# Top-2 expert layer on tokens sorted into 30 tiles of 128 slots, in place of every expert on every token

**Trace summary.** One profiled execution on the slowest core, in us unless ns is written; L12 is line 12 of the kernel. 1 busy time (PEld: TensorE's weight loads), 2 busy tenths in 40 slices (PEclk: granted clock), 3 DMA queues, 4 the chain that ended last, 5 costly groups with the idle time before them and its releaser, 6 DMA issues.

```text
span 287.2 us, 5568 instructions
## 1 busy us (share of the span) xinstructions
PE 218.9 (76%) x2037; PEld 159.0 (55%) x2037; DVE 225.3 (78%) x492; ACT 185.8 (65%) x325; POOL 139.1 (48%) x123
## 2 busy tenths in 40 slices
PE   2696949957869988998799547449898956886826
PEld 2375627735546656665577423337666845774715
DVE  0868968899999968998999997918878798577250
ACT  2258746976627948778688018649786968888202
POOL 1700156799980000998600013846977787347210
PEclk9979985989979979999999968855555795585577
DMA  6995333320005552002700000270000000000000
GB/s 184 323 275 158 99 95 92 86 63 14 3 1 153 73 71 36 0 2 69 98 0 3 0 7 2 83 88 2 2 1 8 2 21 7 0 21 0 3 18 18
DMA packets 13288, 15.68 MB, mean 55 GB/s; under 512 B 850, under 2 KB 8512, under 8 KB 13264
## 3 DMA queue, kind: packets, MB, share of 16 engines
q1 hardware_dynamic: 13264, 15.36, 22.5%
HBM read 9.72 MB, written 2.20 MB: 41 GB/s over the span
## 4 chain that ended last, share of the span: by engine, by line
DVE 23%; PE 21%; issue 8%; ACT 5%; POOL 3%; DMA 3%; SPq 1%; POOLq 0%; DVEq 0%; ACTq 0%
DVE area L1135 7%; PE bank L584 4%; PE bank L678 3%; DVE nm L1164 3%; DVE acc L1144 3%; PE bank L738 3%; DVE xn L975 3%; DMA w_raw<-q_scr 2%; POOL area L398 2%; ACT area L916 2%; ACT area L913 2%; DVE area L1247 1%; DVE area L1133 1%; DMA q_scr<-part 1%; DVE st L964 1%
## 5 line engine op out<-in xcount | busy, mean ns | idle before, releaser
L398 POOL TENSOR_TENSOR area<-area 128x512 f16<-128x512 f32 x47 | 55.6, 1201 | 32.5 <-ACT area L916 32.4
L1135 DVE SCALAR_TENSOR_TENSOR area<-area,sc 128x512 f16<-128x512 f32 x64 | 63.0, 1004 | 6.7 <-ACT area L828 6.1
L839 ACT ACTIVATE area<-bank,cols,sc 128x512 f32<-128x512 f32 x64 | 49.3, 774 | 28.4 <-PE bank L511 17.1
L526 PE MATMUL bank<-w_hi,area 128*128 128x128 f16 (+1 forms) x256 | 49.9, 228 | 8.4 <-DVE area L1135 8.1
L317 POOL TENSOR_TENSOR rstd<-vps,minus_half 128x4 f32<-128x4 f32 (+1 forms) x10 | 9.6, 962 | 95.4 <-DVE vps L969 95.2
L1164 DVE TENSOR_REDUCE nm<-bank 128x2 f32<-128x512 f32 x64 | 42.0, 683 | 13.3 <-PE bank L584 13.2
L527 PE MATMUL bank<-w_lo,area 128*128 128x128 f16 (+1 forms) x256 | 49.4, 228 | 0.0
L528 PE MATMUL bank<-w_hi,area 128*128 128x128 f16 (+1 forms) x256 | 49.4, 228 | 0.0
L913 ACT ACTIVATE area<-bank 128x512 f32<-128x512 f32 x64 | 39.1, 611 | 13.6 <-PE bank L678 11.1
L916 ACT ACTIVATE area<-bank 128x512 f16<-128x512 f32 x64 | 39.2, 613 | 0.0
L584 PE MATMUL bank<-k_st,w_raw 96*128 96x256 bf16 x128 | 30.3, 337 | 11.2 <-DVE nm L1164 7.5
(11 more groups left out here) (199 smaller groups left out, 441.9 us busy)
## 6 DMA issues: line engine op xcount, KB each, us to landing
k_st<-part SPq DMA_DIRECT2D x1, 3264.0 KB
w_raw<-in_L_ffn_W SPq DMA_DIRECT2D x1, 2048.0 KB, 9.3
k_st<-k_scr SPq DMA_DIRECT2D x12, 128.0 KB
w_raw<-q_scr SPq DMA_DIRECT2D x12, 128.0 KB, 4.4
k_scr<-part SPq DMA_DIRECT2D x1, 768.0 KB, 3.3
q_scr<-part SPq DMA_DIRECT2D x2, 384.0 KB, 2.9
ctx_sb<-in_ctx SPq DMA_DIRECT2D x1, 512.0 KB, 4.2
x_sb<-in_x SPq DMA_DIRECT2D x1, 512.0 KB, 5.4
```

The source lines that it names most:

```text
L398: nc.gpsimd.tensor_tensor(pT_lo[:, m % 6, :], pT[:, m % 4, :], pT_hi[:, m % 6, :], ALU.subtract).then_inc(g_plo, 1)
L526: mm(o, h_hi[:, par, c, tok], hi, start=(c == 0 and t == 0), stop=False)
L839: fn(h_raw[:, c, :], bank[:, c, :], ACT.Gelu, scale=col(DESC), bias=cols[:, bass.ds(R_B1 + e * FC + c, 1)]).then_inc(a_gelu, 1)
L1135: stt(h_lo[:, par, c, :], h_raw[:, c, :], col(SH), h_hi[:, par, c, :], ALU.mult, ALU.subtract).then_inc(v_hlo, 1)
```

**Starting point.**

| | us |
|---|---|
| three runs, median (lowest to highest) | 286.48 (284.83 to 290.13) |
| the profiled execution, its time and its span | 289.23, 287.2 |
| first expert product starts / last gated addition ends | 34.96 / 164.66 |
| first exponential of the second attention's pipeline, with its table load | 172.26 |
| busy, PE / DVE / ACT / POOL, of the span | 218.9 / 225.3 / 185.8 / 139.1 |
| granted clock of TensorE: mean; from 110 to 160; from 200 to 220 | 0.81; 1.00; 0.50 |
| VectorE busy from 110 to 160 | 47.95 of 50 |

**Reference program.**

```python
# x, ctx: (4, 256, 128) float32, so 1024 tokens of width 128
x = x + softmax(causal(layernorm(x) @ WQ @ (ctx @ WK).T / sqrt(128))) @ (ctx @ WV)     # one head
# expert layer: 8 experts, 128 -> 512 -> 128, the two best of each token
xt = layernorm(x);  logits = xt @ Wg.T;  top2, idx = top_k(logits, 2);  w = softmax(top2)
h = gelu(einsum('th,ehi->tei', xt, W1) + b1);  o = einsum('tei,eih->teh', h, W2) + b2
x = x + einsum('te,teh->th', gates(w, idx), o)
x = x + attention_16_heads_of_8(layernorm(x), ctx, ctx)      # Wq, Wk, Wv, Wo with biases
x = x + ffn_with_ternary_weights(layernorm(x))               # 128 -> 512 -> 128, relu
```

**Modification.** The router's choice is made first, for each half. Products with a triangular 0/1 matrix (`ranks`) count for each token how many before it chose the same expert; VectorE turns counts into a slot of each token's two choices (`place`), so that the choices of a half lie sorted by expert in 15 tiles of 128 slots, each tile of one expert only, with its number in a register of each engine (`load_experts`). There are 30 such tiles in place of 16 steps of 512 tokens. For each tile VectorE compares a row of slot numbers with the slots of four token tiles and gets four 0/1 matrices of 128x128 float16 (`select`), eight products gather the tile's tokens with them (`arrange`), and ScalarE copies the result from the accumulators. Twelve products, four GELUs of 128x128, one high and one low part of 128x512 (`hidden`), twelve more products and one scaled addition of b2 (`leave`) follow. Each tile's output goes to memory; GpSimd reads the two rows of each token back by indirect transfers (`gather`), and VectorE weighs and adds them (`combine`). ScalarE makes all high parts of W2, GpSimd the low parts of five experts of W2 and of three of W1, VectorE the others; all W1 parts come before the first tile. The queries of the first half and the sixteen early score products with their maxima stand behind the last tile. The ternary weights are made in slots 2 to 7 of the last pipeline.

```diff
     PARTS_AT = {min(n for n in SLOTS if NG * b + NG - 1 in BESIDE[n]) + min(b, 2): b for b in range(1, B)}
-    EARLY = 2
+    TOPK = 2
+    TK = HT * TOPK + E - 1
+    NTILE = 2 * TK
+    TG = (TK + 1) // 2
+    RING_RAW = RING_H = 3
+    RING_O = 4
+    CHUNK = 4
+    NCHUNK = (TK + CHUNK - 1) // CHUNK
+    W1_SELF, W1_POOL, W2_POOL = 1, 3, 5
...
+        xs_all = sb("xs_all", [P, NT, 2 * D], F16)
+        o_sb = sb("o_sb", [P, RING_O, D])
+        gat = ctxT[:].rearrange("p (c t d) -> p c t d", c=TOPK, d=D)
+        lg = sb("lg", [P, 4, NT, E])
+        rt = sb("rt", [P, 5, NT])
+        chosen = sb("chosen", [P, 2, HT + 1, E], F16)
+        less = sb("less", [P, E, E * HT])
+        starts = sb("starts", [P, E])
+        base = sb("base", [P, HT, E])
+        spots = sb("spots", [P, TOPK, HT, E])
+        pos_w = sb("pos_w", [P, TOPK, HT])
...
-            sp.wait_ge(g_kpart, 1)
-            sp.dma_start(k_scr, part[:]).then_inc(d_kw, 16)
-            sp.wait_ge(d_kw, 16)
-            for t in range(TERMS):
+            def key_rows(t):
...
+
+            for K in range(NTILE):
+                h, k = divmod(K, TK)
+                sp.wait_ge(v_o, K + 1)
+                sp.dma_start(o_scr[h][k * P:(k + 1) * P, :], o_sb[:, K % RING_O, :]).then_inc(d_ow[K % RING_O], 16)
+                if K == 9:
+                    sp.wait_ge(g_kpart, 1)
+                    sp.dma_start(k_scr, part[:]).then_inc(d_kw, 16)
+                if K >= TK and K - TK < TERMS:
+                    sp.wait_ge(d_kw, 16)
+                    key_rows(K - TK)
...
-                own(nc.gpsimd.tensor_copy(w2_hi[:, sl, :], w2_raw[:, sl, :]))
-                nc.gpsimd.tensor_tensor(w2_lo[:, sl, :], w2_raw[:, sl, :], w2_hi[:, sl, :], ALU.subtract).then_inc(g_w2, 1)
-                if e == 1:
-                    pool.wait_ge(v_dlg, 1)
-                    nc.gpsimd.tensor_tensor(rt[:, 3], euler[:], rt[:, 2], ALU.pow).then_inc(g_elg, 1)
+            pool.wait_ge(a_w1hi, 1)
+            for e in range(W1_SELF, W1_SELF + W1_POOL):
+                low_of(w1_hi, w1_lo, w1_raw, col(SW1), slice(e, e + 1))
+                if e == W1_SELF + 1:
+                    power(3)
+
+            def select(K):
+                h, k = divmod(K, TK)
+                pool.wait_ge(v_rel, h + 1)
+                if K >= RING_SEL:
+                    pool.wait_ge(p_xT, group_of(K - RING_SEL) + 1)
+                for t in range(HT):
+                    ins = nc.gpsimd.tensor_scalar(sel[:, K % RING_SEL, t, :], lane[:], rel[:, h, t, k:k + 1], None, ALU.is_equal)
+                ins.then_inc(g_sel, 1)
...
+            def gather(h):
+                for i in range(RING_O):
...
+                for i in range(HT):
+                    t = h * HT + i
+                    for c in range(TOPK):
+                        nc.gpsimd.indirect_dma_start(gat[:, c, i, :], None, o_scr[h],
+                                                     bass.IndirectOffsetOnAxis(pos[:, c, t:t + 1], 0)).then_inc(d_og[h], 16)
...
+            selects(0, RING_SEL)
+            gate_power(0)
+            pool.wait_ge(a_w2hi, 1)
+            for e in range(W2_POOL):
+                low_of(w2_hi, w2_lo, w2_raw, col(SW2), slice(e * FC, (e + 1) * FC))
+            selects(RING_SEL, TK)
+            gate_power(1)
...
-
-            power(4)
-
...
+            power(4)
+            for i in range(2):
+                query_rest(0, i)
+            gather(1)
             residual(0)
             power(5)
...
-            for h in range(2):
+            def logits(h):
+                pe.wait_ge(v_xn, 3 + h)
+                tiles_T(xn, 2 + h, range(h * HT, (h + 1) * HT)).then_inc(p_x2T, 1)
+                pe.wait_ge(a_x2T, h + 1)
+                for i in range(HT):
+                    t = h * HT + i
+                    ins = mm(bank[:, 6 + h, i * E:(i + 1) * E], xnT[:, t * P:(t + 1) * P], cols[:, R_WG:R_WG + E], start=True, stop=True)
+                ins.then_inc(p_lg, 1)
+
+            def ranks(h):
+                pe.wait_ge(c_rank, 1)
+                pe.wait_ge(v_chosen, h + 1)
+                o = bank[:, 6 + h, 2 * HT * E:(3 * HT + 1) * E]
+                picks = chosen[:, h].rearrange("p t e -> p (t e)")
+                mm(o[:], before_f[:], picks, start=True, stop=False)
+                for s in range(1, HT + 1):
+                    n = min((HT + 1 - s) * E, HT * E)
+                    ins = mm(o[:, s * E:s * E + n], ones_f[:], picks[:, 0:n], start=False, stop=(s == HT))
+                ins.then_inc(p_rank, 1)
+
+            pe.wait_ge(a_p0T, 2)
+            pe.wait_ge(v_absw2, 1)
+            top_T(7, W2SUM, 1)
+            top_all(7, 1, 2)
+            logits(0)
+            ranks(0)
+            pe.wait_ge(v_topr, 2)
+            logits(1)
+            ranks(1)
+
+            def values_product(h):
+                pe.wait_ge(v_pos, h + 1)
                 for i in range(HT):
                     t = h * HT + i
                     ins = mm(bank[:, 6 + h, i * P:(i + 1) * P], ctxT[:, t * P:(t + 1) * P], w1a[:, 1, :], start=True, stop=True)
                 ins.then_inc(p_v1, 1)
...
+            def arrange(G):
+                h, g = divmod(G, TG)
+                if g == 0:
+                    pe.wait_ge(a_xhi, h + 1)
+                    pe.wait_ge(v_xlo, h + 1)
+                pe.wait_ge(a_xT, G - 1) if G >= 2 else pe.wait_ge(a_x2T, G + 1)
+                o = bank[:, 2 + G % 2, :]
+                at = 0
+                for k in group_slots(G):
+                    K = h * TK + k
+                    pe.wait_ge(v_sel, selected(K, True)) if vector_selects(K) else pe.wait_ge(g_sel, selected(K, False))
+                    for s in range(2):
+                        for t in range(HT):
+                            ins = mm(o[:, at * P:(at + 1) * P], xs_all[:, h * HT + t, s * D:(s + 1) * D], sel[:, K % RING_SEL, t, :],
+                                     start=(at == 0 and t == 0), stop=(k == group_slots(G)[-1] and s == 1 and t == HT - 1))
+                        at += 1
+                ins.then_inc(p_xT, 1)
+
+            def inner(K, e):
+                h, k = divmod(K, TK)
+                G = h * TG + k // 2
+                pe.wait_ge(a_xT, G + 1)
+                if K >= 2:
+                    pe.wait_ge(a_gelu, FC * (K - 1))
+                x = xT[:, 2 * (G % 2) + k % 2, :]
                 for c in range(FC):
-                    inner(h, e + 1, c)
-                    outer(h, e, par, c, first)
-                    if beside:
-                        beside(c)
-
-            def b2_products(c):
-                if c == 1:
-                    pe.wait_ge(v_gate, 1)
-                    pe.wait_ge(v_v1, 2)
-                    tr(bank[0:NT * E, 7, 0:P], lg[:, 4].rearrange("p t e -> p (t e)"), ident[:]).then_inc(p_gT, 1)
-                if c == 3:
-                    pe.wait_ge(d_b2, 16 * NT)
-                    pe.wait_ge(a_gT, 1)
-                    for half in range(2):
-                        r = slice(half * HT * E, (half + 1) * HT * E)
-                        mm(bank[:, 6 + half, :], gateT[r, :], b2_diag[r].rearrange("r t d -> r (t d)"), start=True,
-                           stop=True).then_inc(p_b2, 1)
+                    w = slice(c * P, (c + 1) * P)
+                    hi = w1_hi[:, bass.ds(e, 1), w].rearrange("p a f -> p (a f)")
+                    lo = w1_lo[:, bass.ds(e, 1), w].rearrange("p a f -> p (a f)")
+                    o = bank[:, K % 2, w]
+                    mm(o, hi, x[:, 0:P], start=(c == 0), stop=False)
+                    mm(o, hi, x[:, P:2 * P], start=False, stop=False)
+                    ins = mm(o, lo, x[:, 0:P], start=False, stop=(c == FC - 1))
+                ins.then_inc(p_z, 1)
...
+            pe.wait_ge(v_w1lo, E - W1_POOL)
+            pe.wait_ge(g_wlo, W1_POOL)
+            pe.wait_ge(a_w2hi, 1)
+            ids = {}
+            arrange(0)
+            for K in range(NTILE):
+                h, k = divmod(K, TK)
+                if k == 0:
+                    pe.wait_ge(v_eid, h + 1)
+                if k % CHUNK == 0:
+                    for i, value in enumerate(load_experts(ENGINE.PE, K)):
+                        ids[K + i] = value
+                if k % 2 == 0 and h * TG + k // 2 + 1 < 2 * TG:
+                    arrange(h * TG + k // 2 + 1)
+                inner(K, ids[K])
+                if K == 2:
+                    pe.wait_ge(v_w2lo, E - W2_POOL)
+                    pe.wait_ge(g_wlo, W1_POOL + W2_POOL)
+                if K >= LAG:
+                    outer(K - LAG, ids[K - LAG])
+                if K in (3, 4):
+                    values_product(K - 3)
+                if K == 10:
+                    pe.wait_ge(v_v1, 2)
+                    pe.wait_ge(a_absv, 1)
+                    top_T(6, VSUM, 1)
+                    pe.wait_ge(a_absf, 2)
+                    mm(bank[:, 7, 0:2], ones[:], sc[:, FSUM1:FSUM1 + 2], start=True, stop=True).then_inc(p_absf, 1)
+                if K == 12:
```

(214 more changed lines are left out.)

435 lines of the change are left out of this document (170 added, 265 removed).

**After the run.** Slower: a run takes 13.6% more time than it did.

The changed kernel takes 325.89 us (323.49 to 327.04), against 287.37 for the kernel before in the same comparison: a ratio of 1.136, interval 1.125 to 1.148. It is slower by 38.5 us, where 300 was forecast with a range of 282 to 316. The profiled execution took 327.04 us, with a span of 325.3.

A forecast was written before the change was run, and what follows sets the result against it. VectorE was taken to bound the expert stage: tiles start near 66 us, take about 85, end near 150; some 34 us follow, then the pipeline from 184 takes 115 plus 2, giving 300 us, range 282 to 316.

The forecast's parts named there:

- The uncovered chain: Behind the last tile: query parts, their write and spread, sixteen maxima; some 34 us before the first slot, against 8.
- The serial opening: Before the tiles: routing and placing of two halves, low weight parts on VectorE; tiles start near 66 us instead of 35.
- the length of the tiles' stage: Expert stage: 30 tiles take about 85 us on VectorE; experts end near 150, 15 us earlier.
- The tiles' own pace: Expert stage: about 2.5 us of VectorE work a tile, from high part, low part, addition and four 0/1 matrices.
- the term for the rest: Expert stage: some 12 us for gates, values, scales, combination and normalisation, beside the tiles' own work.
- the faster case: 0/1 matrices cost 0.1 us each, GpSimd disturbs little: 2.0 us a tile, experts end near 134, kernel 279; faster had chance 0.2.
- a tile's 0/1 matrices: VectorE, each tile: four 0/1 matrices at 0.2 us, so 0.8; nearest known was a 128x128 tensor-scalar of 0.28 to 0.375.
- The pipeline: Behind the first slot: starts near 184 instead of 172, takes its 115 us as before plus 2 for ternary weights on GpSimd.

**Why the prediction was wrong.**

**The main cause.** The change takes the second attention's first queries, sixteen score maxima and their ways through memory out from beside the experts and puts them behind them, and its expert stage ends no earlier, so nothing pays for it: the tiles take 98.8 us where the steps took 129.7, but start 35 us later (69.93 instead of 34.96). From the last addition of the experts to the first exponential there are now 37.4 us (168.7 to 206.15), before 7.6 (164.66 to 172.26): 30 of the 38 us. This order alone, given to the kernel before, made it 308.5 us against 288.0: only 20 us slower, as its expert stage then ended at 156.0 without the maxima. The tiled stage ends at 168.7, 12.7 us later than that, and this is most of the other half.

**The uncovered chain: right in kind, a little short.** The prediction had some 34 us from the last tile to the pipeline's first exponential, against 8. Measured were 37.4. The maxima ran at 0.70 us apiece as forecast; the spread took 6.45 us instead of 5.4, and the second half's combination, statistics, normalisation and queries stand on VectorE and TensorE between the maxima and the first exponential (197 to 206 us).

**The serial opening: right in size.** Forecast was a start of the tiles near 66 us, measured 69.93, and the chain of waits from 45 to 67 us is indeed VectorE's small routing operations, mostly of 0.20 us:

```profile
45.16 0.20 DVE lg L1217
...
48.24 1.03 DVE chosen L1221
...
60.30 0.64 DVE lg L1211
...
67.07 0.06 DVE w_lo L1169
```

**The step that failed: the length of the tiles' stage.** The prediction gave the 30 tiles 85 us, some 73 for their work on VectorE and 12 for everything beside it, and let them end near 150. They took 98.8 (69.93 to 168.71), 14 more, and began 4 later; together these 19 us are most of the miss of 26. The tiles' own pace was not slower than forecast: eight tiles at full clock took 18.7 us, 2.34 a tile, or 70 us for thirty. What was mis-sized is the term for the rest, 12 us, which measured some 28, most of it in the filling and in one stretch in the middle. The mechanism of the pace was wrong besides.

First, the engine. The prediction made VectorE the bound, at 2.5 us a tile. VectorE's own work for one tile (comparisons, high and low part, addition) took 2.09 us back to back; with the 0/1 matrices of 23 tiles left out (its busy time from 60 to 180 us fell from 90.5 to 75.0) eight tiles still took 18.7 us and the kernel 326.3. With 12 of 32 products a tile left out it took 324.2, with both 323.6. These two ran in part at a lower clock than the changed kernel, but at full clock, from 90 to 100 us, the shortened tiles passed at the same pace, 4.7 in ten us. What spaces TensorE's products is addresses: a tile's eight groups use weight slices addressed from a register, and in a steady run these start 0.25 us apart, whether they hold three products or two. That is up to 2.0 us, and the gathering products, 0.055 us each, add 0.44. With constant addresses, again without those 0/1 matrices, groups start 0.17 us apart, ten us hold 171 products instead of 124, eight tiles took 16.3 us, and the stage ended 7.7 us earlier. The dense kernel has the same addresses in its first half, but a slice there serves three products of 512 columns (0.215 us each) or twelve of 128 (0.055 each), 0.65 us either way, which covers them. Groups a quarter as long laid them bare. That the forecast pace came so near is luck, and the conclusion that lighter VectorE work would give the faster case was not right. (That faster case was also added up wrong: experts that end near 134, with the 34 us behind them and the pipeline, give some 285 us and not 279.)

Second, the filling of the pipeline had no term. The first tile's products begin at 69.93 and the third `hidden` and first store come at 87.9: 18 us for what the steady pace would make in 7. VectorE's timeline there shows its low part at 2.50 us, later at 0.75, and a 128x4 product for the gates at 1.95 us, later at 0.16. GpSimd works on the parts of the keys beside both; the last line is its own:

```profile
77.91 2.50 DVE L1279 SCALAR_TENSOR_TENSOR area<-area,sc 128x512 f16<-128x512 f32 x1
...
81.57 1.95 DVE L1254 TENSOR_TENSOR rt<-rt 128x4 f32<-128x4 f32 x1
...
84.78 0.75 DVE L1279 SCALAR_TENSOR_TENSOR area<-area,sc 128x512 f16<-128x512 f32 x1
```

```profile
77.67 2.18 POOL L470 TENSOR_TENSOR k<-k,part 128x1024 f32<-128x1024 f32 x1
```

The Trainium skill, GPSIMD Engine Reference, section 1 (Specifications), says that GpSimd shares its SBUF interfaces with VectorE and that VectorE instructions with two SBUF inputs contend. The trace agrees: the low part has two, and takes 2.50 us while GpSimd is busy, 0.75 us when it is not. The prediction had allowed 1.00.

Third, the stretch from 110.36 to 128.43 us, in which four tiles' additions took 18.1 us instead of the steady 9.4: 8.7 more. TensorE stops for 2.5 us at 111.7 until VectorE has the scale of the values, and its granted clock is 0.50, the 1.2 GHz level, from 115 to 120 us, with groups 0.32 us apart. Then the four comparisons of one tile take 3.70 us beside GpSimd's work on the values, where the next tile's take 0.73:

```profile
123.62 3.70 DVE L1270 TENSOR_SCALAR area<-lane,rel 128x128 f16<-128x128 f16 x4
...
128.69 0.73 DVE L1270 TENSOR_SCALAR area<-lane,rel 128x128 f16<-128x128 f16 x4
```

```profile
124.91 2.21 POOL L506 TENSOR_TENSOR w_raw<-v,w_raw 128x1024 f16<-128x1024 f32 x1
```

Alone, a tile's 0/1 matrices cost about what was forecast (0.8 us), though the 0.28 us that the forecast gave a 128x128 tensor-scalar belongs to a copy from the accumulators; the tensor-scalar took 0.34 at the median. The prediction priced TensorE nowhere in the tiles, and not its clock: after its idle time in the routing the granted clock is 0.50 from 60 to 70 us, and 0.50 to 0.52 again from 80 to 90.

But a local gain is not the kernel's. With TensorE kept busy in the opening the clock was full from 80 to 110 us and the tiles ran 2.4 us ahead up to 144.7 us; then VectorE waited 6.6 us for the stores of earlier tiles instead of 3.2, and the kernel took 327.0 us. With the keys' transfers issued by another engine these waits were gone and the stage ended 2.9 us earlier, yet the median was 327.1. The combination of the first half stands in VectorE's order and begins between 150.7 and 158.6 us in all runs that kept the order; in none of them did VectorE wait for the gathered rows, while moving it four tiles forward made VectorE wait 7.85 us for them and the last tile end later (178.8 us). How the 28 us divide exactly, and what the stage would take with several of these causes removed at once, stays open.

**The pipeline: nearly right.** It took 119.2 us (206.15 to the end) against 115.0 (172.26 to 287.2); forecast were 2 us more.

**To carry to other kernels.**

Before a stage is shortened, list what runs in its shadow: work that moves out from beside it costs its whole latency, and memory round trips and single-engine reductions cost most. When tiles get smaller, what is paid per group rather than per element (here up to 0.25 us for each group with a register-addressed weight slice, against 0.165 us of products) becomes the pace; read the starts of the products, not the busy share, which said 97% in both cases. Lighten one suspected engine before believing that it is the bound.

**What the runs showed of the hardware that was not expected.**

- In a steady run of groups of two or three TensorE products of 128 columns, whose loaded or streamed weight slices are addressed from a register, each group starts 0.24 to 0.25 us after the one before; with constant addresses three such products take 0.17 us. Within 1.2 us behind a stop or behind products with constant addresses, register-addressed groups too came 0.16 to 0.17 us apart (55 of some 180 distances). The two register operations that the trace shows for a group are only 0.046 to 0.055 and 0.032 us.
- TensorE reads as busy for 9.68 of 10 us both at 131 and at 171 products in that time, at the same full clock: each product's record is 0.22 us long, while the next starts 0.055 us later, so busy time says little of throughput.
- An indirect gathering transfer of 128 rows of 512 bytes occupies GpSimd for 0.94 us and the next follows 0.3 us later; with the keys' transfers among them the last of eight took 9.85 us to land, with those moved away 3.95.
- Comparing a row of 128 float16 values with one value for each partition took VectorE 0.25 us at the median, hardly less than the 0.28 us of a 128x128 float32 copy from the accumulators. Four in a row overlap and take 0.73 us together; beside GpSimd's tensor work four took 3.70.
